# High-part products first for the first block, its right half turned first, and the first gate ahead of row scaling and a split

## The edit

For block 0 the output products of chunks 14 and 15 go through `output_high_first`, which now takes a list of chunks: all products that have the high part of o as one operand come first, then it waits for the low part and does those with o_lo. In `turn_y(0)` columns 2 and 3 (the right half) are turned before columns 0 and 1, and the wait for the left half stands between them. On ScalarE `gate_curve(0)` goes ahead of `norm_rows(1)`; on VectorE `make_gate(0)` goes ahead of the split of the last pair chunk, whose low part the second half of `up(1)` reads. Products and sizes stay the same.

```diff
@@ -578,28 +578,35 @@
                                        w(("wo", o), slice(n * DIM, (n + 1) * DIM)), o == 0 and n == 0, o == OUT_PARTS - 1 and n == 1)
                 return mm
 
-            def output_high_first(o, b):
-
-                g, pair = divmod(o, 2)
-                pe.wait_ge(o_hi_done, BLOCKS * g + b + 1)
-                pe.wait_ge(w_split, plain_no(("wo", o)) + 1)
-                places = [((2 * pair + n) * P, slice(n * DIM, (n + 1) * DIM)) for n in range(2)]
-                for at, cols in places:
-                    for part in w(("wo", o), cols):
-                        pe.matmul(ps_out[b][:, :], o_hi[:, g % 2, b, at:at + P], part, start=False, stop=False)
-                pe.wait_ge(o_split, BLOCKS * g + b + 1)
-                for at, cols in places:
-                    pe.matmul(ps_out[b][:, :], o_lo[:, g % 2, b, at:at + P], w(("wo", o), cols)[0], start=False, stop=False)
+            def output_high_first(parts, b):
+
+                places = []
+                for o in parts:
+                    g, pair = divmod(o, 2)
+                    pe.wait_ge(o_hi_done, BLOCKS * g + b + 1)
+                    pe.wait_ge(w_split, plain_no(("wo", o)) + 1)
+                    for n in range(2):
+                        at, hi, lo = (2 * pair + n) * P, *w(("wo", o), slice(n * DIM, (n + 1) * DIM))
+                        places.append((g, at, hi))
+                        pe.matmul(ps_out[b][:, :], o_hi[:, g % 2, b, at:at + P], hi, start=False, stop=False)
+                        pe.matmul(ps_out[b][:, :], o_hi[:, g % 2, b, at:at + P], lo, start=False, stop=False)
+                pe.wait_ge(o_split, BLOCKS * (parts[-1] // 2) + b + 1)
+                for n, (g, at, hi) in enumerate(places):
+                    mm = pe.matmul(ps_out[b][:, :], o_lo[:, g % 2, b, at:at + P], hi, start=False,
+                                   stop=parts[-1] == OUT_PARTS - 1 and n == len(places) - 1)
+                return mm
 
             def turn_y(b):
 
-                pe.wait_ge(normed, b + 1)
                 if b == 0:
                     pe.wait_ge(right_normed, 1)
                     pe.wait_ge(o_split, UNITS)
                 else:
                     pe.wait_ge(y_split, b)
-                for k in range(KD):
+                    pe.wait_ge(normed, b + 1)
+                for n, k in enumerate((2, 3, 0, 1)):
+                    if b == 0 and n == 2:
+                        pe.wait_ge(normed, 1)
                     mm = pe.transpose(ps_turn[:, k * P:(k + 1) * P], rows[:, b, k * P:(k + 1) * P], id_sb[:, :])
                 mm.then_inc(y_turned, 1)
 
@@ -743,10 +750,10 @@
             output(parts[:1], [0], [0])
             turn_probs(UNITS - 1)
             output(parts[:1], [0], [1])
-            output(parts[1:], [0]).then_inc(out_done, 1)
+            output_high_first(parts[1:], 0).then_inc(out_done, 1)
             values(UNITS - 1)
             output(parts[:1], [1])
-            output_high_first(parts[1], 1)
+            output_high_first(parts[1:2], 1)
             turn_y(0)
             output(parts[-1:], [1]).then_inc(out_done, 1)
 
@@ -915,8 +922,8 @@
             low_hi(0)
             for chunk in STEP_SPLITS[0][1:]:
                 split_w(chunk)
+            gate_curve(0)
             norm_rows(1)
-            gate_curve(0)
             gate_hi(0)
             split_y(1)
             gate_curve(1)
@@ -1260,9 +1267,9 @@
             low_lo(0)
             variance(1)
             factors(1)
+            make_gate(0)
             for chunk in STEP_SPLITS[0][1:]:
                 split_w(chunk)
-            make_gate(0)
             split_g(0)
             split_y(1)
             make_gate(1)
```

## The computation

```python
x = L0_attn_x                                  # (2, 1024, 512) f32
x = layernorm(x + attn(x))                     # 32 query heads, 8 key heads of 128, rope, causal window of 128
x = layernorm(x + ffn(x))                      # hidden 1376, rank 16
# attn: out = softmax(mask(q @ k.T * 128**-0.5)) @ v ; out @ wo
# lora(x, w, a, b) = x @ w.T + (x @ a.T) @ b.T * 2.0
# ffn:  lora(silu(lora(x, w1, a1, b1)) * lora(x, w3, a3, b3), w2, a2, b2)
```

## Where the time went without the edit

| | us |
|---|---|
| median of 3 runs | 241.89 (241.18 to 242.06) |
| profiled execution, its own time | 241.73 |
| its span, slowest core | 240.0 |
| TensorE busy (PE) | 231.9 (97%) |
| VectorE busy (DVE) | 185.0 (77%) |
| ScalarE busy (ACT) | 151.3 (63%) |
| GpSimd busy (POOL) | 123.2 (51%) |

### One profiled run, no edit

How to read it: one execution, slowest core, us unless ns; L and a number is a source line. 1 busy time by engine, 2 the same in 40 slices (tenths; PEclk the granted TensorE clock), 3 DMA queues, 4 the chain that set the end, 5 groups by cost and what they waited for, 6 DMA issues and landing times.

```text
span 240.0 us, 4285 instructions; the slowest of 8 cores (238.9 to 240.0 us)
## 1 busy us (share of the span) xinstructions
PE 231.9 (97%) x1529; PEld 210.4 (88%) x1529; DVE 185.0 (77%) x282; ACT 151.3 (63%) x328; POOL 123.2 (51%) x126
## 2 busy tenths in 40 slices
PE   6999999999999999999999999999999999999990
PEld 2899899998998989999989999988779989999980
DVE  1568798889989989978989887858586568588664
ACT  3466877786597496595875857647624446666442
POOL 0037988899589859965987749533300000000003
PEclk9999999999999999999999999999999999999998
DMA  6999257153454825526345400199941237860002
GB/s 152 287 274 277 99 189 210 42 179 87 132 171 135 211 54 179 175 95 204 115 159 167 156 28 4 42 310 279 301 153 28 83 92 259 212 250 4 1 0 87
DMA packets 12117, 35.30 MB, mean 147 GB/s; under 512 B 1472, under 2 KB 1856, under 8 KB 12096
## 3 DMA queue, kind: packets, MB, share of 16 engines
q1 hardware_dynamic: 11952, 34.90, 47.9%
q10 hardware_dynamic: 144, 0.13, 0.2%
HBM read 34.50 MB, written 0.52 MB: 146 GB/s over the span
## 4 chain that ended last, share of the span: by engine, by line
PE 89%; DVE 4%; ACT 3%; DMA 2%; issue 0%; ACTq 0%
PE ps_proj L433 11%; PE ps_proj L434 11%; PE ps_proj L435 11%; PE ps_outs L433 7%; PE ps_scores L543 7%; PE ps_outs L434 7%; PE ps_outs L435 7%; PE ps_pt L553 3%; PE ps_proj L519 3%; PE ps_o L435 3%; PE ps_o L434 3%; PE ps_o L433 3%; PE ps_scores L433 2%; PE ps_scores L434 2%; PE ps_scores L435 2%; DMA x_raw<-x_cols 2%
## 5 line engine op out<-in xcount | busy, mean ns | idle before, releaser
L1027 DVE TENSOR_TENSOR w_lo<-w_raw,w_hi 128x1024 fp32r<-128x1024 f32 (+1 forms) x51 | 72.5, 1432 | 6.9 <-ACT w_hi L789 6.7
L789 ACT ACTIVATE w_hi<-w_raw 128x1024 fp32r<-128x1024 f32 (+2 forms) x56 | 51.4, 942 | 4.7 <-DMA w_raw<-weights 4.4
L954 POOL TENSOR_TENSOR swapped<-swapped,cos_sin 128x512 f32<-128x512 f32 (+1 forms) x24 | 29.9, 1248 | 36.2 <-ACT swapped L810 36.2
L824 ACT ACTIVATE probs<-ps_scores,neg_max 128x128 f32<-128x128 f32 x64 | 22.7, 367 | 24.4 <-DVE neg_max L1096 24.3
L433 PE MATMUL ps_proj<-x_hi,w_hi 128*128 128x256 f32 (+1 forms) x120 | 36.2, 301 | 0.0
L434 PE MATMUL ps_proj<-x_lo,w_hi 128*128 128x256 f32 (+1 forms) x120 | 34.8, 290 | 0.0
L435 PE MATMUL ps_proj<-x_hi,w_lo 128*128 128x256 f32 (+1 forms) x120 | 34.7, 289 | 0.0
L980 POOL TENSOR_SCALAR_AFFINE_SELECT masked<-pt_hi 128x512 fp32r<-128x512 f32 x32 | 26.4, 847 | 12.5 <-ACT pt_hi L831 12.5
L988 POOL TENSOR_TENSOR rstd<-var_eps,minus_half 128x1 f32<-128x1 f32 x3 | 1.7, 556 | 60.2 <-DVE var_eps L1134 60.2
L970 POOL TENSOR_TENSOR q_rot<-by_cos,swapped 128x512 f32<-128x512 f32 x16 | 30.7, 1920 | 2.4 <-DVE by_cos L1073 0.3
L433 PE MATMUL ps_outs<-w_hi,o_hi 128*128 128x512 f32 x62 | 24.7, 398 | 0.3 <-DVE o_lo L1027 0.3
(11 more groups left out here) (205 smaller groups left out, 620.1 us busy)
## 6 DMA issues: line engine op xcount, KB each, us to landing
w_raw<-weights SPq DMA_DIRECT2D x41, 512.0 KB, 4.4
w_raw<-weights SPq DMA_DIRECT2D x12, 256.0 KB, 4.0
w_raw_more<-weights SPq DMA_DIRECT2D x5, 512.0 KB, 8.2
w_raw_more<-weights SPq DMA_DIRECT2D x7, 320.0 KB, 4.5
x_raw<-x_cols SPq DMA_DIRECT2D x4, 384.0 KB, 6.6
w_raw<-weights SPq DMA_DIRECT2D x4, 320.0 KB, 8.3
w_raw_more<-weights SPq DMA_DIRECT2D x3, 256.0 KB, 5.8
rows<-x_rows SPq DMA_DIRECT2D x1, 512.0 KB, 4.5
```

What stands on the lines that cost most here:

```text
L789: act.activation(w_hi[:, split_slot(chunk), 0:wide], raw_of(chunk, slice(0, wide)), ACT.Copy).then_inc(w_hi_done, 1)
L824: e = act.activation(place, merged_row, ACT.Exp, bias=neg_max[:, s:s + 1], accum_out=sums[:, s:s + 1])
L954: pool.tensor_tensor(part, part, table, ALU.mult).then_inc(by_sin_done, 1)
L1027: dve.tensor_tensor(out_, full, hi, ALU.subtract).then_inc(done, 1)
```

## Measured

The edit hardly moved the run time (-0.38%).

| | before | after |
|---|---|---|
| median of 10 runs, us | 241.74 | 240.92 |
| ratio, with 95% interval | | 0.9962 (0.9946 to 0.9979) |
| profiled spans, mean of 8 cores, us | 239.26 | 238.35 |

The ratio is that of the undisturbed runs; one run of the new kernel, at 269.21 us, is left out of it as disturbed. It stands for 0.92 us less, between 0.51 and 1.31; the medians of all ten runs differ by 0.82 and the spans by 0.9.

The account below looks back on a forecast made before the run. TensorE was taken to bound the kernel, so only gaps in its stream could be won: 0.44 + 0.2 + 0.1, about 0.75 us, giving 241.15 us. The expected range was 240.5 to 241.8 us, with 0.73 for within 0.5%.

Parts of the forecast that it names:

- The first gap: Output product behind the L435 one at 169.69 us waits for VectorE's o_lo; high-part products cover it, 0.44 us won.
- the chain moves up with TensorE: Last values, row statistics and factors run through TensorE's stream, so all move up by the same 0.44 us.
- The second gap: Block 0's turns wait for ScalarE's left half; two right-half turns of about 0.1 us fit in, 0.2 us goes.
- The third: First gate's turn: its 0.2 us wait goes, but the later split delays the up step's second half; 0.1 us kept.
- The way in which it could have ended slower: Moved split holds the up step's second half and later gates a microsecond beyond the gaps' gain: 242.2 us; slower 0.04.

## Review

### Why the prediction was right, and what its sum missed

- **Main cause, shown.** TensorE's stream had three gaps between the last output products and the first up steps, and the new order fills them; the largest, a wait for the low part of o between two output products, is worth 0.54 us. On every core the stretch from the first output product after the last turns of the probabilities to the first down product fell from about 25.70 us to between 24.76 and 24.87. The 168.3 us ahead of it and the 45.2 us behind it kept their length. The time fell from 241.74 to 240.92 us, a ratio of 0.9962 (0.9946 to 0.9979). The prediction said 0.75 us and 241.15 us, in a range of 240.5 to 241.8, most likely within half a per cent; the measured time lies in it. That range reaches from hardly any gain to almost twice the forecast, so the time alone says little of the steps; the stretches between marks of TensorE's stream do.
- **The first gap was the right place, and was sized too small.** The prediction took 0.44 us, the time from where the next product could have started to where it did start behind VectorE's low part of o. With the new product order alone the stretch up to the last values fell from 4.08 to 3.54 us, 0.54. The missing 0.1 us is the restart. In a running stream the next product follows after 0.23 us, since its weight load starts 0.24 us ahead of it (the load of the product at 169.69 starts at 169.45). Behind the wait, load and product both start at 170.36 and the next product comes after 0.34, 0.11 later than in the stream. The Trainium skill says in "TensorE: Matmul & The Clock Gate", section "Step-by-step: what each phase is for", that the next tile's weights load while the present matmul runs; the traces agree (169.45 against 169.69), and show that a load that itself waits doesn't get this overlap (both at 170.36).
- **The wait, and not the number or order of products, is the cause.** With the low part only written earlier, and no product moved, the step at the old gap was 0.23 us and the output products spanned 3.33 us instead of 3.85; the new order gives 3.31. That kernel was slower all the same, 241.41 us against 240.89, as a later mask held the value products behind.
- **That the chain moves up with TensorE held.** The prediction said that row statistics and factors keep their distance to the last values. With the product order alone the stretch from the values to the turns was 4.35 us against 4.33, and 0.52 us arrived at the first down product.
- **The second gap was sized right.** It said that two turns of the right half fit into the wait for the left, for 0.2 us. With the turn order alone the stretch to the turns fell by 0.25 us, the turns with what follows took 0.03 longer, and 0.22 was left.
- **The third was right with both of its signs.** It said that 0.2 us of waiting for the gate goes, and that the split behind the gate comes late for the second half of the up step, so that 0.1 stays. With the gate alone moved up, the stretch to its turn fell by 0.19 us and the next one grew by 0.07, with TensorE's weight load starting 0.05 us after the split's end. It put the end of the split 5.30 us behind the first up product, and with the gate alone moved up it came there at 5.29. The way in which it could have ended slower, a split that holds the up step by a microsecond, is this 0.07.
- **The parts add up.** Up to the first down product they give alone 0.52 us (the product order), 0.22 (the turns) and 0.05 to 0.13 (the gate, on the three cores that kept the common step of the products), 0.79 to 0.87 in all; together they gave 0.82 to 0.86 on five cores. On the other cores a faster step, told below, adds 0.1 in both kernels that have it: 0.20 to 0.22 for the gate alone, and 0.93 or 0.94 together.

### What to carry to other kernels

Where one engine is full, list the gaps of its stream and fill each with work whose operands are already there; here products by the high part stood ready 1.4 us before the low part. Price a gap from the start of the last product ahead of it to the second product behind it, since the first one behind a wait pays for its weight load in the open, 0.1 us here. Before an operation is moved on an engine that is not the bottleneck, look at which other engine works beside its new place and which consumer comes next: the gate's move cost 0.07 us of its 0.19, and writing the low parts ahead of a split closed the same first gap but let a mask come late, 0.5 us lost where 0.5 was to be won.

### What the runs showed of the hardware

- With the low parts written first and the 128x1024 split of VectorE after them, two selects of GpSimd took 2.28 us instead of 1.22, and the last values waited for the mask; the kernel was 0.23% slower (ratio 1.0023, 1.0013 to 1.0034). VectorE's 0.68 us subtraction with one input in PSUM lay beside the same selects before, and there they took 1.22. The split has both inputs in SBUF. The Trainium skill, "SBUF — State Buffer", section "SBUF: two separate sides", says that VectorE with two SBUF inputs and a GpSimd operation that reads SBUF exclude each other on a shared port pair for a whole instruction. The 1.06 us more beside a split of 1.22 us agrees with that, and so does the kernel before: of its 512 selects of this size on eight cores, the 77 that began during a split of a weight with more than 0.11 us of it left took 1.08 to 1.64 us and ended 0.49 or 0.50 us after it, while the 427 that began with none running took at most 0.64 us.
- From the second half of `up(1)` on, three of eight cores of the new kernel, and five of eight with the gate alone moved, run their 256-column products at a step of 0.113 to 0.114 us instead of 0.118, at a granted clock of 1.00 in both (cores 0 and 5 of the new kernel, 184 to 194 us). That saves these cores another 0.1 us up to the first down product (24.76 against 24.86). It appears only where this half starts right behind the split's end, and not on all such cores; why is open.
